# Chunk-wise waits for normalised tokens, tokens written by ScalarE, and later weight splits in a transformer layer

### What is the reference?

```python
y = tgt
yn = _ln(y, dec_n1_s, dec_n1_b)
y = y + _mha(yn, yn, dec_sa_in_w, dec_sa_in_b, dec_sa_out_w, dec_sa_out_b, sb)
y = y + _mha(_ln(y, dec_n2_s, dec_n2_b), memory, dec_ca_in_w, dec_ca_in_b, dec_ca_out_w, dec_ca_out_b, cb)
h = _ln(y, dec_n3_s, dec_n3_b)
y = y + (jax.nn.relu(h @ dec_ff1_w.T + dec_ff1_b) @ dec_ff2_w.T + dec_ff2_b)
```

### Which lines change?

The first product of the kernel, and the first query product of each group in the output stage, waits before each chunk's matmuls for that chunk instead of for all four. In the opening, ScalarE's root comes ahead of its wait for the column loads. In the output stage ScalarE writes the normalised tokens (`centre`), for which VectorE computes the negated mean times the inverse deviation; and ScalarE and VectorE take the next group's chunks two at a time at m = 2 and m = 3, as TensorE transposes them. One of the steps for the maxima moves one product forward, and the last does too. In the cross attention GpSimd splits weight chunk n two slots later.

```diff
--- before.py
+++ after.py
@@ -139,11 +139,12 @@
     return ap.bitcast(F32)
 
 
-def product(pe, out, terms):
+def product(pe, out, terms, arrived=lambda c: None):
 
     n = 3 * len(terms)
     k = 0
-    for (sh, sl), (mh, ml) in terms:
+    for c, ((sh, sl), (mh, ml)) in enumerate(terms):
+        arrived(c)
         for s, m in ((sh, mh), (sh, ml), (sl, mh)):
             last = pe.matmul(out, s, m, start=(k == 0), stop=(k == n - 1))
             k += 1
@@ -199,7 +200,7 @@
 
 
 
-    def __init__(self, k, name, sb_cols, ident, room=None, split=(), stats=None):
+    def __init__(self, k, name, sb_cols, ident, room=None, split=(), stats=None, shift=None):
         self.ident, self.cols = ident, sb_cols
         self.stat6, self.mv, self.std, self.rstd = stats or (
             k.sb(f"{name}_stat6", [P, TT, 6]), k.sb(f"{name}_mv", [P, TT, 2]), k.sb(f"{name}_std", [P, TT]),
@@ -208,6 +209,7 @@
         self.hi = [hi for hi, _ in split] + [k.sb(f"{name}_hi{i}", [P, KC, GW], F32R)[:] for i in range(len(split), 2)]
         self.lo = [lo for _, lo in split] + [k.sb(f"{name}_lo{i}", [P, KC, GW], F32R)[:] for i in range(len(split), 2)]
         self.tp = [k.ps(f"{name}_tp{i}", [P, GW]) for i in range(2)]
+        self.shift = shift
         self.s = k.sems(name, "stat counted aggr eps std rstd normed turned scaled hi low")
 
     def start(self, pe):
@@ -231,6 +233,11 @@
         dve.tensor_scalar(self.std[:], self.mv[:, :, 1], EPS, None, ALU.add).then_inc(s["eps"], 1)
         dve.wait_ge(s["std"], g.n + 1)
         dve.reciprocal(self.rstd[:], self.std[:]).then_inc(s["rstd"], 1)
+        if self.shift is not None:
+            dve.wait_ge(s["rstd"], 2 * g.n + 1)
+            waits(dve, s["normed"], TT * g)
+            dve.scalar_tensor_tensor(self.shift[:], self.mv[:, :, 0], -1.0, self.rstd[:], ALU.mult, ALU.mult).then_inc(s["rstd"], 1)
+            return
         dve.wait_ge(s["rstd"], g.n + 1)
         waits(dve, s["turned"], KC * g)
         for i in range(TT):
@@ -240,6 +247,15 @@
     def root(self, act, g):
         act.wait_ge(self.s["eps"], g.n + 1)
         act.activation(self.std[:], self.std[:], ACT.Sqrt).then_inc(self.s["std"], 1)
+
+    def centre(self, act, g, x):
+
+        s = self.s
+        act.wait_ge(s["rstd"], 2 * g.n + 2)
+        waits(act, s["turned"], KC * g)
+        for i in range(TT):
+            act.activation(self.xn[:, i, :], x[:, i, :], ACT.Identity, bias=self.shift[:, i:i + 1],
+                           scale=self.rstd[:, i:i + 1]).then_inc(s["normed"], 1)
 
     def transpose(self, pe, g, chunks=range(KC)):
         s = self.s
@@ -273,6 +289,9 @@
 
     def wait_ready(self, pe, g):
         pe.wait_ge(self.s["low"], KC * g + KC + 1)
+
+    def chunk_ready(self, pe, g, c):
+        pe.wait_ge(self.s["low"], KC * g + c + 2)
 
     def pair(self, par, c, cols=slice(None)):
         return self.hi[par][:, c, cols], self.lo[par][:, c, cols]
@@ -359,7 +378,7 @@
 
 TABLES_FROM, TABLES_EVERY = 15, 3
 FIRST_STEPS = 13
-FIRST_AT = {88: (0, 1), 89: (2, 3), 90: (4, 5), 91: (6, 7), 92: (8, 9), 93: (10,), 94: (11,), 95: (12,)}
+FIRST_AT = {88: (0, 1), 89: (2, 3), 90: (4, 5), 91: (6, 7), 92: (8, 9), 93: (10, 11), 94: (12,)}
 
 
 def project(k, io, dr, ident, w, split, pair):
@@ -666,7 +685,8 @@
             norm.transpose(pe, group(0))
             for i in range(NG):
                 g = group(i)
-                norm.wait_ready(pe, g)
+                if i:
+                    norm.wait_ready(pe, g)
                 for m in range(NM):
                     p = NM * i + m
                     if m in (4, 5) and i + 1 < NG:
@@ -680,7 +700,10 @@
                     else:
                         t = slice((m - 2 * KC) * P, (m - 2 * KC + 1) * P)
                         terms = [(norm.pair(g.par, c, t), (wh[:, c, 2 * D:], wl[:, c, 2 * D:])) for c in range(KC)]
-                    product(pe, ring[p % NR][:], terms).then_inc(s["mm"], 1)
+                    if p == 0:
+                        product(pe, ring[0][:], terms, lambda c: norm.chunk_ready(pe, group(0), c)).then_inc(s["mm"], 1)
+                    else:
+                        product(pe, ring[p % NR][:], terms).then_inc(s["mm"], 1)
                     for u in AT.get(p, ()):
                         encode(*u)
                     for a in FIRST_AT.get(p, ()):
@@ -701,8 +724,8 @@
 
             act.wait_ge(en["ones"], 1)
             act.activation(warm[:], ones[:, 0:1], ACT.Sqrt).then_inc(en["warm"], 1)
+            norm.root(act, group(0))
             act.wait_ge(s["cols"], 48)
-            norm.root(act, group(0))
             norm.scale(act, group(0), 0, (s["mm"], 0))
             for i in range(NG):
                 g = group(i)
@@ -1489,8 +1512,8 @@
                         pool.wait_ge(s["brow"], 16)
                     pool.wait_ge(s[f"y{e % YB}"], 16 * (e // YB) + 16)
                     pool.tensor_tensor(y[:, e % YB], y[:, e % YB], brow[:], ALU.add).then_inc(s["added"], 1)
-                n = q + LEAD + 1
-                if n <= jobs:
+                n = q + LEAD - 1
+                if 0 < n <= jobs:
                     if n < jobs:
                         split.load(pool, n)
                     split.split(pool, n - 1)
@@ -1751,7 +1774,7 @@
             bcol = k.sb(f"{name}o_bcol", [P, KC])
             qst = k.sb(f"{name}o_qst", [P, KC, 2, GW], F32R)
             qps = [k.ps(f"{name}_qps{i}", [P, GW]) for i in range(2)]
-            norm = Norm(k, f"{name}_ln", lncols, ident, norm_room(early[5]))
+            norm = Norm(k, f"{name}_ln", lncols, ident, norm_room(early[5]), shift=k.sb(f"{name}_ln_shift", [P, TT]))
             sq = k.sems(f"{name}q", "mm hi ev held q0 q1 q2 q3 ahead")
         block = k.block()
         ncol = 48 if wq else 16
@@ -1857,14 +1880,16 @@
                 if left >= 2:
                     project(g + 2)
                 if wq:
-                    norm.wait_ready(pe, g)
                     for m in range(KC):
                         if left and m >= KC // 2:
                             norm.transpose(pe, g + 1, range(2 * m - KC, 2 * m - KC + 2))
                         waits(pe, sq["ev"], KC * g + m)
                         cols = slice(m * P, (m + 1) * P)
-                        product(pe, qps[m % 2][:], [((wq[0][:, c, cols], wq[1][:, c, cols]), norm.pair(g.par, c))
-                                                    for c in range(KC)]).then_inc(sq["mm"], 1)
+                        terms = [((wq[0][:, c, cols], wq[1][:, c, cols]), norm.pair(g.par, c)) for c in range(KC)]
+                        if m == 0:
+                            product(pe, qps[0][:], terms, lambda c: norm.chunk_ready(pe, g, c)).then_inc(sq["mm"], 1)
+                        else:
+                            product(pe, qps[m % 2][:], terms).then_inc(sq["mm"], 1)
             run(pe, NG, slot)
 
         @block.scalar
@@ -1879,6 +1904,7 @@
             act.sem_inc(s["hi"], 2 * KC)
             if wq:
                 norm.root(act, Step(0, 0))
+                norm.centre(act, Step(0, 0), y[:, 0])
             high(Step(0, 2))
             act.wait_ge(s["cols"], ncol)
             if wq:
@@ -1887,12 +1913,13 @@
             def slot(g, left):
                 if wq and left:
                     norm.root(act, g + 1)
+                    norm.centre(act, g + 1, y[:, 1 - g.par])
                 if left >= 3:
                     high(g + 3)
                 if wq:
                     for m in range(KC):
-                        if left and m == KC // 2:
-                            norm.scale(act, g + 1, 1 - g.par, (sq["mm"], KC * g))
+                        if left and m >= KC // 2:
+                            norm.scale(act, g + 1, 1 - g.par, (sq["mm"], KC * g), range(2 * m - KC, 2 * m - KC + 2))
                         act.wait_ge(sq["mm"], KC * g + m + 1)
                         waits(act, sq[f"q{m}"], 16 * g)
                         act.activation(qst[:, m, 0, :], qps[m % 2][:], ACT.Identity,
@@ -1948,8 +1975,8 @@
                     residual(g + 2, left >= 3)
                 if wq:
                     for m in range(KC):
-                        if left and m == KC // 2:
-                            norm.low(dve, g + 1, 1 - g.par)
+                        if left and m >= KC // 2:
+                            norm.low(dve, g + 1, 1 - g.par, range(2 * m - KC, 2 * m - KC + 2))
                         dve.wait_ge(sq["hi"], KC * g + m + 1)
                         dve.scalar_tensor_tensor(qst[:, m, 1, :], qps[m % 2][:], bcol[:, m:m + 1],
                                                  raw(qst[:, m, 0, :]), ALU.add, ALU.subtract).then_inc(sq["ev"], 1)
```

### Where does the old version spend its time?

How to read it: one execution, slowest core, us unless ns; L and a number is a source line. 1 busy time by engine, 2 the same in 40 slices (tenths; PEclk the granted TensorE clock), 3 DMA queues, 4 the chain that set the end, 5 groups by cost and what they waited for, 6 DMA issues and landing times. The chain is left out here.

```text
span 2808.8 us, 40054 instructions
## 1 busy us (share of the span) xinstructions
PE 2705.2 (96%) x12704; PEld 1794.2 (64%) x12704; DVE 1602.1 (57%) x3851; ACT 1238.1 (44%) x2624; POOL 417.4 (15%) x497
## 2 busy tenths in 40 slices
PE   7999989999999999999999889889999999999998
PEld 6788854444444444444444378767778888888886
DVE  5554367777777777777777288567643222122211
ACT  2322114555555555555555433488843323332231
POOL 5000021000000000000000422088557000000000
PEclk9999988999999999999999999999999999999999
DMA  7656653222222222222222388455431000000000
GB/s 222 220 187 207 196 155 80 69 68 67 69 69 69 69 70 69 69 68 62 58 60 49 101 219 255 179 178 181 154 115 40 31 30 31 30 0 30 31 16 16
DMA packets 138949, 272.96 MB, mean 97 GB/s; under 512 B 24885, under 2 KB 56117, under 8 KB 133498
## 3 DMA queue, kind: packets, MB, share of 16 engines
q1 hardware_dynamic: 133530, 255.14, 31.5%
q0 software_dynamic: 5216, 15.33, 1.9%
HBM read 176.02 MB, written 99.98 MB: 98 GB/s over the span
## 5 line engine op out<-in xcount | busy, mean ns | idle before, releaser
L1277 ACT ACTIVATE sa_pr<-sa_st 128x512 f32<-128x512 f32 (+3 forms) x1280 | 611.0, 532 | 538.2 <-DVE sa_st L1340 294.7
L1243 PE MATMUL sa_ov<-sa_pr,sa_v 128*33 128x512 f32 (+3 forms) x2560 | 535.8, 540 | 0.0
L1324 DVE TENSOR_REDUCE sa_part<-sa_mp 128x1 f32<-128x512 f32 x760 | 408.3, 584 | 115.0 <-PE sa_mp L1222 114.4
L1232 PE MATMUL sa_st<-sa_q,sa_k 97*128 97x512 f32 (+3 forms) x1280 | 441.7, 413 | 18.2 <-ACT sa_pr L1277 13.7
L1232 PEld LDWEIGHTS sa_st<-sa_q,sa_k 97*128 97x128 f32 x1280 | 217.0, 190 | 319.7 <-ACT sa_pr L1277 214.3
L1222 PE MATMUL sa_mp<-sa_k,sa_q 96*128 96x512 f32 (+1 forms) x1256 | 362.3, 382 | 10.6 <-PEq L1204 5.5
L1321 DVE CUSTOM_DVE_ANT_0 sa_mp<-sa_mp,sa_ub 128x512 f32<-128x512 f32 (+1 forms) x496 | 308.4, 665 | 76.9 <-PE sa_mp L1222 75.0
L148 PE MATMUL ff_f<-sa_q,ff_w 128*128 128x512 f32 x1024 | 336.5, 390 | 2.9 <-PEq L2039 2.9
L2034 PE MATMUL ff_o<-ff_w,ca_q 128*128 128x512 f32 x1280 | 330.2, 392 | 3.6 <-DVE ca_q L2085 3.6
L2085 DVE TENSOR_TENSOR ca_q<-ca_v,ca_q 128x512 fp32r<-128x512 f32 x128 | 95.8, 749 | 379.5 <-ACT ca_q L2069 379.5
L1243 PEld LDWEIGHTS sa_ov<-sa_pr,sa_v 128*33 128x33 f32 x2560 | 122.2, 111 | 256.6 <-issue 208.2
(11 more groups left out here) (239 smaller groups left out, 3283.7 us busy)
## 6 DMA issues: line engine op xcount, KB each, us to landing
sa_q<-scratch_q SPq DMA_DIRECT2D x96, 256.0 KB, 7.6
sa_k<-scratch_k SPq DMA_DIRECT2D x96, 256.0 KB, 8.6
scratch_q<-sao_qst SPq DMA_DIRECT2D x32, 512.0 KB, 4.2
ca_q<-scratch_q SPq DMA_DIRECT2D x32, 512.0 KB, 4.3
scratch_q<-sa_q SPq DMA_DIRECT2D x28, 512.0 KB, 7.8
scratch_k<-sa_q SPq DMA_DIRECT2D x28, 512.0 KB, 5.5
sa_v<-scratch_v SPq DMA_DIRECT2D x16, 528.0 KB, 13.5
scratch_o<-sa_osb SPq DMA_DIRECT2D x128, 66.0 KB
```

The source lines that it names most:

```text
L1232: pe.matmul(st[bank(u, h)][:, 0:w], ks[n.par][:, h, kb * P:(kb + 1) * P], qs[n.par][:, h, g * GW + c0:(g + 1) * GW], start=True, stop=True ...
L1243: last = pe.matmul(ov[64 * h:64 * h + VW, c0:GW], vs[n.par][:, kb, h, :], pr[:, u % 4, h, 0:GW - c0], start=(u in opens), stop=(u in ends))
L1277: act.activation(pr[:, u % 4, h, 0:w], st[bank(u, h)][:, 0:w], ACT.Exp, scale=SCALE).then_inc(s["exp"], 1)
L1324: dve.tensor_reduce(to, tile, AX_X, ALU.max).then_inc(s["red"], 1)
```

### What were the times without the change?

| | before |
|---|---|
| median of 3 runs | 2810.82 us (2808.09 to 2813.54) |
| the profiled execution, its span | 2810.91 us, 2808.8 us |
| PE busy | 2705.2 us (96%) |
| DVE busy | 1602.1 us (57%) |
| ACT busy | 1238.1 us (44%) |
| POOL busy | 417.4 us (15%) |
| `sa_qps` matmuls of the output stage | first at 1646.2 us, last at 1817.1 us |

### Faster or slower?

Run time stayed within half a per cent, down by 0.36%.

| | before | after |
|---|---|---|
| median, 11 runs each | 2810.82 us (2804.12 to 2813.87) | 2800.63 us (2793.40 to 2802.28) |
| ratio of the times | | 0.9964, 95% interval 0.9956 to 0.9972 |
| the profiled execution, its span | 2810.91 us, 2808.8 us | 2802.28 us, 2800.3 us |
| DVE busy | 1602.1 us | 1583.8 us |
| ACT busy | 1238.1 us | 1261.8 us |

The change gains 10.2 us by the medians. The profiled execution after is the slowest of its 11, so its span lies only 8.5 us under the one before.

What follows compares the result with a forecast made beforehand. TensorE is busy 96% of the span, so only its idle stretches and the slow matmuls behind them can be won. Opening 5, output stage 10 and cross attention 2 make 17 us, less 1 given back: 2795 us, between 2786 and 2805.

Steps and rivals of the forecast that it cites:

- the output stage: Output stage: token writes on ScalarE and evictions in TensorE's order gain 8 us of wait and 3 of clock, less 1: 10 us.
- the opening: Kernel start: an earlier root and the first product by chunk gain 5 us, of which one may be given back.
- the cross attention: Cross attention: weight splits beginning two chunks later free GpSimd at the start, where transposes waited 3.7 us: 2 us gained.
- the wait for evictions: Output stage: TensorE waited 10.4 us for VectorE's evictions and 4.3 us for ScalarE's chunks; 8 us of wait counted as gained.
- The clock: Output stage: matmul pairs behind long waits take 1.06 us instead of 0.62; 3 us counted as gained.
- the encoder's chain: Opening: with the weight splits on GpSimd, it may take back one of the 5 us gained.

### Why was the prediction right in the whole and wrong in the opening?

The time was forecast at 2795 us, with a range of 2786 to 2805, and measured at 2800.6 us: right in direction and inside the range, 10.2 us gained instead of 16. That the number held is in part luck: the opening gave nothing, the output stage gave some 4 us more than was counted, and some 6 us of what the stages gained did not reach the median, for which the sum had no term. The steps:

**The output stage was forecast to gain 10 us, and it did more: 13.9 us in the trace.** This is the main cause of the measured outcome. VectorE's copies of the query products out of TensorE's accumulators (its evictions) came late because VectorE wrote the normalised tokens itself, partly beside GpSimd's bias adds; they had held TensorE for 10.4 us, and after the change they hold it for 0.3 us. With all of the output stage's part and nothing else the kernel took 2801.40 us, 8.2 us less, and the stage 198.9 us instead of 213.3. With only the token writes moved to ScalarE (and the first query product by chunk) the kernel took 2800.24 us, 11.0 us less than the kernel before measured with it, and the stage 201.8 us; with only the chunk order changed (and the same by-chunk wait) it took 2807.42 us, 2.2 us less, and 6.7 us of the waits stayed. The mechanism was the one named: four writes took VectorE 4.89 us beside GpSimd's bias adds, and 1.92 us where GpSimd was quiet; on ScalarE they took 2.93 us beside such adds. The Trainium skill, "Advanced Engine Details and Errata", section "VectorE Performance Modes", says that VectorE's second port into SBUF is shared with GpSimd, so that VectorE's two-port instructions and GpSimd's block each other; the 4.89 and 1.92 us agree. The chunk order has a part of its own: two waits of 1.15 us at the end of the stage, in slots where the writes took VectorE only 1.92 us, stayed at 1.08 us with the writes moved and were gone with the order changed. Of the terms, the wait for evictions was forecast to shrink by 8 us and shrank by 10.1. The clock was forecast to give 3 us, and TensorE's busy time for the same 896 matmuls fell by 2.9 us, though not as counted: the granted clock stood at 1.2 GHz for 3.4 us each from 1657, 1708 and 1760 us before, and these three dips went, but the dip of 3.4 us from 1633 us became one of 6.8 us from 1638 us, and a new one of 3.4 us stood at 1611 us. The transposes' first wait for ScalarE, of 3.6 us before, is 3.9 us after. The 13.9 us are one pair of traces. The kernel with only the opening changed, whose output stage is the old one, took 210.7 us there with 8.7 us of waits for evictions; the four kernels with the whole new stage took 198.2 to 199.4 us, so the stage gained 11.3 us at the least and 15.1 at the most.

**The opening was forecast to gain 5 us less 1, and gained nothing.** This step failed. The lead itself was sized right: the first product began at 18.5 us instead of 24.0. The error was to allow one microsecond for the encoder's chain and to follow the lead no further than the first product. TensorE's next need was the encoder's squares, which ScalarE makes behind the root of the next group, and that root waits for VectorE's statistics. VectorE did not pass the lead on: the root ran at 29.1 us instead of 30.0. So TensorE waited 3.7 us for the squares, and with slower matmuls behind the wait (the granted clock was 1.2 GHz from 30.3 to 33.7 us) it stood at 43 us where it had stood before (43.07 against 42.86 us). With the opening's part alone the kernel took 2810.25 us, ratio 1.0003 (0.9994 to 1.0012). When the squares were moved ahead of the root, VectorE's first eviction held TensorE instead, for 3.5 us, and the lead was gone at 44 us all the same.

**The cross attention was forecast to gain 2 us, and it did.** It took 262.3 us instead of 264.4, and the transposes' wait for GpSimd fell from 3.7 to 1.6 us. Without the later weight splits, but with the faster output stage in front of it, that wait was 4.0 us. The three traces with the later splits have this stage at 262.3 to 262.8 us, the five without at 264.4 to 266.1. The splits did not run by themselves, and in the pair before and after TensorE's idle time in the stage fell by only 1.0 us, while the granted clock stood at 1.2 GHz for 10 us instead of 17; so how the 2 us divide between the wait and the clock stays open.

**A give-back that I had not counted.** Two stages that the change does not touch are longer in the profiled execution. Feed forward is 1.3 us longer. The timelines of its first matmuls, before and then after, show why:

```profile
2081.48 0.50 PE L148 MATMUL ff_f<-sa_q,ff_w 128*128 128x512 f32 x1 [2.89 <-PEq L2039]
2081.82 0.40 PE L148 MATMUL ff_f<-sa_k,ff_w 128*128 128x512 f32 x1
2082.06 0.63 PE L148 MATMUL ff_f<-sa_q,ff_w 128*128 128x512 f32 x2
```
```profile
2071.67 0.79 PE L149 MATMUL ff_f<-sa_q,ff_w 128*128 128x512 f32 x1 [2.90 <-PEq L2066]
2072.26 0.63 PE L149 MATMUL ff_f<-sa_k,ff_w 128*128 128x512 f32 x1
2072.69 1.05 PE L149 MATMUL ff_f<-sa_q,ff_w 128*128 128x512 f32 x2
```

TensorE idles 2.9 us in both, but after it a pair takes 1.05 us instead of 0.63; the granted clock was 1.2 GHz from 2071.5 to 2074.9 us after the change, and 2.4 GHz at this place before. All six traces with a changed output stage have feed forward at 716.8 to 718.3 us; the two without (before, and the opening alone) have 715.6 and 715.7 us. The other stage is self attention, 5.1 us longer. TensorE did not idle longer in it (33.9 us against 35.1). The granted clock was 1.2 GHz for some 48 us near its start and 7 us at 1027 us, against 34 us before. Over the eight traces the stage is, in the main, long where this time is long: 1209.6 us with 31 us of the lower clock, 1210.9 and 1212.2 with 34, 1213.3 with 38, 1212.8 and 1215.1 with 44, 1214.8 with 48, and 1217.3 with 55. What that time hangs on stays open. The three longest (1214.8, 1215.1, 1217.3) are the full change and two variants of it, but neither the moved maxima steps (1215.1 without them), nor the opening alone (1213.3), nor the output stage alone (1212.8) does it. So how much of the 5.1 us is the change's doing and how much is chance was not settled. The two profiled executions had mean clocks of 0.987 before and 0.983 after, which by the line through the executions before (1.5 us for each 0.001) would be some 6 of the 7.5 us that are missing between them. Between kernels at the equal clock of 0.986 the full change gains 11.1 us, still 5 us under the 16.0 us of the two stages; the spread of the output stage between traces of the same code, 2.5 us, may be part of that, and the rest has no cause that a run shows.

### What carries over to other kernels?

Move work off the engine that ends the wait, and look at what it costs beside its neighbour: four writes took 1.92 us alone and up to 5.96 us next to GpSimd's adds, and where they had taken 1.92 us, moving them left TensorE's wait as it was (1.08 us instead of 1.15). When a start is pulled forward, list what the engine needs next and in which program order its makers stand; a lead lives only as far as the next such gate, here 12 us after the start. A gain of a few microseconds before a short idle stretch can come back as slow matmuls after it, so compare executions at equal mean clock as well before giving a rest of 5 us a cause, and remember that this also takes out what the change itself did to the clock.

### What did the runs show of the hardware that was not expected?

An idle stretch of TensorE of the same length had two outcomes. After 2.89 us of idle the first feed-forward matmuls ran at full speed before the change, after 2.90 us they did not (0.63 and 1.05 us for a pair). In the opening of the kernel with the squares moved ahead of the root, a wait of 3.50 us was followed by 12 matmuls in 5.49 us; 12 others had taken 3.01 us just before it. The Trainium skill, "TensorE: Matmul & The Clock Gate", Part 1, says that half speed is the default, that activity releases it, and that the point of change depends on where the first matmul lands against a watch which does not reset with the kernel; that agrees with the two rows of 2.9 us, and it would let a stage that ends earlier lose time at the next one. No run here moved only the phase. The mean granted clock of one and the same kernel ran from 0.982 to 0.988 over 26 executions and its time with it, by about 1.5 us for each 0.001; that spread, 12 us in all, is larger than the gain that was measured.
